# Moving the retention state's products and update from before the scores to after the head pair

## The diff under test

`kvmm` and `mupd` keep their code. They are emitted no longer before the scores of their head pair, but at the end of the pair's loop body, after the retention result has been copied out and squared. `crossmm` stays where it was.

```diff
-                    if STAGE >= 4 and not last_j:
-                        def kvmm(e, c=c, ksl=ksl, nA=nA, nB=nB):
...
-                        m_kv = p.do("tensor", kvmm,
-                                    waits=[m_ktev, m_Mcast[c]] + m_vevc,
-                                    mark=True)
-                        m_vst_guard[c] = m_kv
-
                     if STAGE < 4:
                         continue
...
                         m_cross = p.do("tensor", crossmm,
                                        waits=m_qkev[c] + [m_Mcast[c]] + ret_free,
                                        mark=True)
-                    if not last_j:
+                    if False:
                         def mupd(e, c=c, gA=gA, gB=gB):
...
                         m_sq_prev[c % 2] = m_gn_stat
                     if not last_j:
+                        def kvmm(e, c=c, ksl=ksl, nA=nA, nB=nB):
...
+                        m_kv = p.do("tensor", kvmm,
+                                    waits=[m_ktev, m_Mcast[c]] + m_vevc,
+                                    mark=True)
+                        m_vst_guard[c] = m_kv
+                        def mupd(e, c=c, gA=gA, gB=gB):
...
+                        m_Mcast[c] = p.do("vector", mupd,
+                                          waits=[m_kv, m_Minit,
+                                                 m_cross if j > 0 else None],
+                                          mark=True)
                         m_ret_bank_prev[0] = m_revB
                         m_ret_bank_prev[1] = Mark("m_scalar", m_revA.value)
```

More of the change, by code:

```diff
@@ L752, in build @@
                     if not last_j:
+                        def kvmm(e, c=c, ksl=ksl, nA=nA, nB=nB):
+                            last = None
+                            for u in range(4):
+                                e.matmul(P[5][0:64, 0:64],
+                                         ktok[:, ksl + 128 * u:ksl + 128 * u + 64],
+                                         vst[:, 1024 * u + 64 * nA:1024 * u + 64 * nA + 64],
+                                         start=(u == 0), stop=(u == 3),
+                                         tile_position=(0, 0), skip_group_check=True)
+                                last = e.matmul(
+                                    P[4][64:128, 0:64],
+                                    ktok[:, ksl + 128 * u + 64:ksl + 128 * u + 128],
+                                    vst[:, 1024 * u + 64 * nB:1024 * u + 64 * nB + 64],
+                                    start=(u == 0), stop=(u == 3),
+                                    tile_position=(0, 64), skip_group_check=True)
+                            return last
@@ new lines, in build @@
+                        m_kv = p.do("tensor", kvmm,
[3 more added lines that the diff above has]
+                        def mupd(e, c=c, gA=gA, gB=gB):
+                            e.tensor_add(Ms_f[0:64, 64 * c:64 * c + 64],
+                                         Ms_f[0:64, 64 * c:64 * c + 64],
+                                         P[5][0:64, 0:64])
+                            e.tensor_add(Ms_f[64:128, 64 * c:64 * c + 64],
+                                         Ms_f[64:128, 64 * c:64 * c + 64],
+                                         P[4][64:128, 0:64])
+                            e.drain()
+                            e.tensor_scalar(Ms_f[0:64, 64 * c:64 * c + 64],
+                                            Ms_f[0:64, 64 * c:64 * c + 64],
+                                            float(gA ** 512), None, ALU.mult)
+                            e.tensor_scalar(Ms_f[64:128, 64 * c:64 * c + 64],
+                                            Ms_f[64:128, 64 * c:64 * c + 64],
+                                            float(gB ** 512), None, ALU.mult)
+                            e.drain()
+                            return e.tensor_copy(Ms_b[:, 64 * c:64 * c + 64],
+                                                 Ms_f[:, 64 * c:64 * c + 64])
```

## What the kernel has to compute

```python
# attention part; 16 heads of 64 columns, sequence of 2048
q = einsum('bsnd,nde->bsne', xh, wq)   # k and v in the same way
D = where(diff >= 0, exp(safe * log(gammas)), 0.0)   # decay gamma ** (s - t)
scores = einsum('bsnd,btnd->bnst', q, k) * D
ret = einsum('bnst,btnd->bsnd', scores, v)
# group norm of ret per head, gate = x @ w1, out = silu(gate) + norm, out @ w2
# then layer norm, and a mixture of 8 experts with a shared expert
```

## Where the time went without the edit

| what | value |
|---|---|
| time, median of 3 | 2056.74 us (2055.6 to 2199.17) |
| time of the profiled execution | 2046.78 us |
| its span, slowest core | 2044.8 us (cores 2029.7 to 2044.8) |
| TensorE matmuls busy | 1527.2 us (75%) |
| VectorE busy | 844.0 us (41%) |
| ScalarE busy | 394.4 us (19%) |
| mean DMA rate | 33 GB/s |

### Profiler output for the unedited kernel

How to read it: one execution, slowest core, us unless ns; L and a number is a source line. 1 busy time by engine, 2 the same in 40 slices (tenths; PEclk the granted TensorE clock), 3 DMA queues, 4 the chain that set the end, 5 groups by cost and what they waited for, 6 DMA issues and landing times.

```text
span 2044.8 us, 21082 instructions; the slowest of 8 cores (2029.7 to 2044.8 us)
## 1 busy us (share of the span) xinstructions
PE 1527.2 (75%) x7156; PEld 613.8 (30%) x7156; DVE 844.0 (41%) x1534; ACT 394.4 (19%) x771; POOL 24.9 (1%) x34
## 2 busy tenths in 40 slices
PE   0554655465546576289989999999999999999970
PEld 0111111111111211134434444444444444444430
DVE  0355645574557476432222333333333333333333
ACT  2322132213221311111112111111111111111100
POOL 1000000000000000000000000000000000000000
PEclk9655675567556755689989999999999999999985
DMA  9000010001000000700050222203022222214015
GB/s 140 1 0 1 0 42 1 1 1 41 1 1 0 21 1 0 136 10 1 1 82 1 42 42 40 44 1 68 15 42 42 42 42 42 42 23 79 2 43 184
DMA packets 41353, 67.27 MB, mean 33 GB/s; under 512 B 3858, under 2 KB 16530, under 8 KB 41250
## 3 DMA queue, kind: packets, MB, share of 16 engines
q0 software_dynamic: 26432, 48.65, 14.4%
q1 hardware_dynamic: 14818, 17.29, 2.6%
HBM read 101.96 MB, written 12.58 MB: 56 GB/s over the span
## 4 chain that ended last, share of the span: by engine, by line
PE 60%; DMA 13%; DVE 13%; issue 5%; ACT 5%; DVEq 3%; POOL 0%; ACTq 0%; SPq 0%; POOLq 0%
PE P L1183 18%; PE P L1215 16%; DMA we_sb<-we 9%; PE P L424 3%; PE P L1048 3%; PE P L1101 3%; PE P L1059 3%; PE P L690 3%; PE P L851 3%; PE P L643 2%; DVE scr L361 2%; ACT ktok L559 2%; DMA xj<-x 2%; DVE s_sb L674 2%; DMA x1rl<-x1s 2%
## 5 line engine op out<-in xcount | busy, mean ns | idle before, releaser
L1183 PE MATMUL P<-x2st,we_sb 128*128 128x512 bf16 x2048 | 451.7, 382 | 5.7 <-DMA we_sb<-we 5.7
L1215 PE MATMUL P<-htil,we_sb 128*128 128x512 bf16 x1984 | 435.1, 380 | 7.5 <-DMA we_sb<-we 7.4
L1194 ACT ACTIVATE hs_scr<-P 128x512 bf16<-128x512 f32 x256 | 153.0, 598 | 763.2 <-PE P L1183 759.8
L1227 DVE TENSOR_TENSOR acc<-acc,P 128x512 f32<-128x512 f32 x248 | 170.6, 688 | 253.2 <-PE P L1215 253.2
L1183 PEld LDWEIGHTS P<-x2st,we_sb 128*128 128x128 bf16 x2048 | 198.8, 98 | 250.8 <-issue 19.0
L1215 PEld LDWEIGHTS P<-htil,we_sb 128*128 128x128 bf16 x1984 | 193.9, 98 | 244.8 <-issue 13.3
L1201 DVE TENSOR_TENSOR htil<-hs_scr,bcomb 128x512 bf16<-128x512 bf16 x256 | 108.9, 425 | 348.5 <-ACT hs_scr L1194 348.5
L690 PE MATMUL P<-s_sb,vst 128*64 128x512 bf16 (+3 forms) x128 | 58.4, 456 | 74.0 <-DVE s_sb L674 74.0
L424 PE MATMUL P<-xlnj,w1a_sb 128*128 128x512 bf16 x256 | 67.3, 420 | 60.2 <-DVE x2st L398 48.2
L851 PE MATMUL P<-xlnj,w2a_sb 128*128 128x512 bf16 x224 | 64.9, 443 | 36.9 <-DVE xj L861 36.9
L667 DVE SCALAR_TENSOR_TENSOR s_sb<-P,gmn_sb,masks_sb 128x512 bf16<-128x512 f32 (+3 forms) x128 | 70.2, 548 | 34.3 <-PE P L649 32.8
(11 more groups left out here) (165 smaller groups left out, 1286.4 us busy)
## 6 DMA issues: line engine op xcount, KB each, us to landing
we_sb<-we POOLq DMA_DIRECT2D x16, 2048.0 KB, 13.9
out<-acc SPq DMA_DIRECT2D x4, 2048.0 KB, 7.8
xj<-x POOLq DMA_DIRECT2D x4, 1024.0 KB, 24.8
x1s<-xj SPq DMA_DIRECT2D x4, 1024.0 KB, 4.4
wgu_sb<-wgu POOLq DMA_DIRECT2D x1, 4096.0 KB, 29.3
x1rl<-x1s SPq DMA_DIRECT2D x4, 1024.0 KB, 10.3
w1a_sb<-w1a POOLq DMA_DIRECT2D x1, 2048.0 KB, 22.5
w2a_sb<-w2a POOLq DMA_DIRECT2D x1, 2048.0 KB, 34.6
```

The lines of the kernel that those rows point to most:

```text
L1183: last = e.matmul(bank[:, :], we1_sb[:, 1024 * k + 128 * f:1024 * k + 128 * f + 128], x2st[:, ST * k + 512 * j:ST * k + 512 * j + 512], st ...
L1194: e.activation(hs_scr[:, hsl:hsl + 512], bank[:, :], AF.Silu),
L1215: last = e.matmul(bank[:, :], we2_sb[:, 1024 * f + 128 * m:1024 * f + 128 * m + 128], htil[:, pslot + 512 * f:pslot + 512 * f + 512], star ...
L1227: e.tensor_add(acc[:, ST * m + 512 * pj:ST * m + 512 * pj + 512], acc[:, ST * m + 512 * pj:ST * m + 512 * pj + 512], bank[:, :]),
```

## Expected

One serial chain per head pair through TensorE, ScalarE and VectorE was taken to bound the attention blocks; 3.1 us gained less about 1.0 returned, net 2.1 over 24 pairs, gives about 50 us: 2006 us, range 1985 to 2030.

## On the chip

Faster: a run takes 3.1% less time than it did.

The kernel after takes 1994.9 us (median of 9 runs) beside 2056.99 us (median of 10): 62 us less, a ratio of 0.9689 with a 95% interval of 0.9672 to 0.9706.

What follows compares the result with a forecast made beforehand.

Steps and rivals of the forecast that it cites:

- The gain per pair: Attention blocks: third mask product near 5.2 us after q scaling instead of 8.33, gaining 3.1 us; net 2.1 us a pair.
- about 1.0 us of the update comes back each pair: Between retention-result copy and next pair's scaling: the 1.22 us update fills about 0.30 us idle, returning about 1.0 us.
- The way to no gain: Pair end: kv products and bank copies serialise, update follows, next scaling slips about 3 us; within 2% had chance 0.26.

## Looking back

### Why the prediction was right

**The main cause.** Before the change, two in-order queues held each head pair behind one ScalarE instruction group, the 1.75 us eviction of the k tokens. In TensorE's queue the kv products waited about 2 us for it with the cross product and the first scores behind them; in VectorE's the state update waited for those products with the mask products behind it. Neither the cross product nor the first scores nor their mask products needed the k tokens. With products and update at the end of the pair, the cross product, the first scores and most of the first mask product run beside the eviction. From one scaling of q to the next a pair went from 13.37 to 10.72 us in the blocks with a cross product and from 12.81 to 10.64 us in the first. The attention blocks, from the first scaling to the shared expert, became 55.3 us shorter on one core (786.3 to 731.0), and the other seven agree; that is the bulk of the 62 us between the medians (2056.99 and 1994.9). Putting back only a wait for the eviction ahead of the cross product and the first scores made a pair 12.78 us instead of 10.72 and the kernel 2042.32 us instead of 1994.9: 2.06 of the 2.65 us are that overlap.

**Both moves were needed, which the prediction assumed and didn't show.** With the update alone moved the kernel took 2047.88 us, with an interval for the ratio that reaches from no gain to 0.9923; with the kv products alone behind the first scores, 2047.72 and 2048.85 us; before, in the same session, 2054.76 us. Each alone gained some 7 us, both 62 us. In the attention blocks, where the eight cores differ little, each alone left 775 to 780 us of some 785, both together 731, because each alone leaves the other queue standing at the same eviction. The Trainium skill, in "PSUM — Partial Sum Buffer", section "Engine vs sequencer instructions", says that VectorE's queue is strict FIFO and that matmuls start and complete in program order. The traces agree: with the kv products alone moved, VectorE idled 3.14 us in front of the update while scores that it could have masked were done.

**The gain per pair was right in kind and too small.** The prediction put the third mask product 5.2 us after the scaling instead of 8.33; it came after 4.82. It had reckoned the end of the eviction, which frees the banks of the second scores, at a fixed 4.49 us after the scaling; in the kernel after it is 3.99 (483.00 + 1.75 - 480.76). From the third mask product to the copy of the retention result it takes 3.90 us instead of 4.04. So the way from scaling to copy is 3.65 us shorter, where 3.1 was forecast. The pair that the prediction read, and put in the second block, lies in the third; the numbers hold as read, and a pair of the second takes the same 13.37 us.

**Why the eviction ended earlier after the scaling.** The prediction said that about 1.0 us of the update comes back each pair because it now stands ahead of the next scaling. The scaling is indeed later by 1.0 us (2.00 instead of 1.00 us after the copy of the retention result). But the path to the next pair's second scores runs through the v products, their eviction and the k-token eviction, and that one starts only 0.50 us later (4.24 instead of 3.74 us after the copy). This is the same half microsecond as above, seen from the copy, and not a second one: 3.65 - 1.0 = 2.65 us gained a pair where 2.1 was forecast. Put as a price, half of the update hides beside TensorE's work: with the update left out a pair takes 10.20 us, so it costs 0.52 us and not 1.0. The 2.17 us of the first block come nearer to the forecast by chance. The prediction used for all 24 pairs what it had read in a block with a cross product; in the first block the third mask product had stood 7.75 us after the scaling, not 8.33, so there was less to gain.

**A cost that the prediction made too small.** At the end of each of the three blocks the last pair's kv products stand behind the group norm's statistics in TensorE's queue, and its update ahead of the group norm's arithmetic in VectorE's. From the copy of the retention result to that arithmetic it takes 3.93 us (358.89 to 362.82) instead of 2.31 (400.53 to 402.84). The prediction had charged this pair 1.0 us like the others, so the 1.6 us exceed it by 0.6 a block, 2 in all. The sum on one core of both traces: the 21 steps from scaling to scaling within the three blocks became 50.9 us shorter, the last pair of each block, from its scaling to the group norm's arithmetic, 5.7 us shorter in all, and everything else up to the shared expert 1.3 us longer, which makes the 55.3.

**The way to no gain didn't come.** It had the kv products and the copies out of the same two banks serialise, at 3 us a pair. They hardly touch: by the trace, in which the ends of matmuls are modelled, the last products run from 478.63 to 478.87, and the copies start at 478.75 and 478.76. VectorE's copy starts after 0.57 us of waiting for the retention products, as before, and the copies take what they took, 579 ns on ScalarE and 0.69 us on VectorE in both traces. Products and copies use different halves of the partitions; the Trainium skill, in "PSUM — Partial Sum Buffer", section "PSUM bank collisions raise a hardware error", quotes that two engines may access one bank at the same time in different quadrants, and the trace agrees as far as this short overlap goes. Whether longer products would collide with the copies no run here shows.

**What stays open.** The profiled executions differ by 52 us, the attention blocks by some 54 and the medians by 62. The times of before that the ratio is taken from range from 2045.91 to 2059.26 us in one session. The stage from the shared expert on, whose work is the same, took 1158.8 to 1165.9 us on the eight cores before and 1158.0 to 1171.0 after, so the cores of one execution differ by 7 and by 13 us there. What sets that spread was not tried, and the 7 or 8 us of the 62 that the attention blocks don't hold are not accounted for.

### What to carry to other kernels

When an instruction waits, ask what stands behind it in its engine's queue and whether that needs the same thing; here a new order alone took TensorE's idle time ahead of kv products, scores and retention products from 128.9 to 64.1 us, and VectorE's ahead of update and mask products from 118.3 to 79.1 us. Count the waits of all instructions that the new order touches: the update's own wait fell from 84 to 8 us, but part of that went over to the mask products. Look for the same wait in every queue before moving anything: moving one of the two steps was worth some 7 us, moving both 62. And price a moved step at its new place along the path that sets the end, not by the delay of the instruction right behind it: that delay was 1.0 us, the price 0.52 a pair.

### What was not expected of the hardware

Matmuls in the attention blocks got no higher clock although TensorE idled less: the second block has a mean granted clock of 0.61 of full speed in both traces, nearer to the 1.2 GHz level than to 2.4 GHz, at 113.07 us busy of 205.05 before and 113.41 of 184.19 after. A score product of 512 columns took 0.60 us before and 0.58 to 0.61 us after; over the expert stage, at a mean granted clock of 0.96, a product of 512 columns took 380 to 384 ns.
